# Two PSUM banks in turn for the 128 x 1024 transposes, with the small accumulator P7 moved into bank PB0

## The chip, the cores and the metric

One Trainium2 chip; the kernel runs on 8 cores at once, each with its own two of the sixteen batch rows (2 x 2048 tokens of width 1024) and a full copy of the weights. No core talks to another. The metric is device microseconds of the slowest core from the first to the last instruction, with the launch around it.

## The reference

One layer over x of shape (16, 2048, 1024): a layer norm, an additive-attention branch and a quantised feed-forward branch, both added to x.

```python
xn = layernorm(x)
q, k, v = xn @ Wq, xn @ Wk, xn @ Wv
alpha = softmax(q / 32, axis=-1);  gq = sum(q * alpha, over tokens)
p = gq * k
beta = softmax(p / 32, axis=-1);   gk = sum(p * beta, over tokens)
attn = q + (gk * v) @ Wr
# bitlinear(a, w): a rounded to 8 bits per token, w rounded to -1, 0, 1 times its mean magnitude
ffn = bitlinear(silu(bitlinear(xn, w_gate)) * bitlinear(xn, w_up), w_down)   # 1024 -> 4096 -> 1024
y = x + attn + ffn
```

## The kernel before

Each core works on 32 tiles of 128 tokens (`NT` = 32, 16 per batch row). The program is written as one list of operations per engine. Every operation names the buffers that it reads and writes (`Buf`), and from these the helper `op` works out the waits on semaphores; a buffer can have aliases, whose writers and readers are waited for too when it is written. Each engine runs its own list strictly in the order in which the operations were written down. Four stages follow each other:

- **Projections and statistics** (`p1_batch`, `stA` to `stD`, `p2_tile`, once per batch row). Per tile, `stB` normalises and rounds on VectorE (DVE) with ScalarE (ACT); `stC` transposes the normalised tile `xn16` on TensorE (PE) with eight 128 x 128 transposes into PSUM bank `PT` (L396), copies it to SBUF as `xnT_s` on ACT (L400), and multiplies it by Wq, Wk and Wv into `PA`, `PB` and `PC` (L409). `stD` reads these: ACT copies `PB` (L421) and `PC` (L425) out, DVE takes the maximum of `PA` (L430), and two matmuls into `P7` (L460) each followed by a DVE addition that reads `P7` (L464) sum up the global query. `p2_tile` does the like for the global key (L496, L500).
- **Weight rounding** (`emit_passB`): loads, ACT and DVE; two weight matrices end in SBUF, the third goes to HBM.
- **Gate and up** (`f1_head`, `f1_jj`, `f1C_pair`). Per tile, eight transposes into `PT` (L622), an ACT copy (L626), then 128 matmuls into `PB` (gate) and `PA`/`PC` (up); the product is rounded to 8 bits by a chain of ACT and DVE operations (L693 to L719) and stored.
- **Down and output** (`f2A` to `f2D`, steps `s_` of the last loop). `f2A` loads tile s+2: `z_hq` (128 x 4096, SP queue), `z_v` and `z_acc` (ACT queue). `f2B(s)` forms `z_u` on DVE (L796) and then makes five groups of eight transposes: one of `z_u` (L803) and four of `z_hq` (L814). Every group goes into the one bank `PT` and is copied out by ACT (L807, L818) before the next group may write. `f2C(s-1)` follows in PE's list: 16 matmuls with Wr into `PB` (L830) and 64 with w_down into `PA` or `PC` (L844), from the transposed tiles of the step before. `f2D(s-2)` adds the parts on DVE (L854 to L861) and stores the result.

Ahead of the last stage PE sums the rows of w_down through `P7` (L764 to L777). PSUM has eight banks of 2 KB per partition: `PA`, `PB` and `PC` take two each, `PT` one (1024 values of bf16) and `P7` one.

Of the kernel before, what the change touches and what calls it, by code (L numbers as in the profile page):

```python
# [5 lines left out]
F32 = mybir.dt.float32  # L6
BF16 = mybir.dt.bfloat16
# [6 lines left out]
D = 1024  # L14
# [89 lines left out]
def build_nc():  # L104
    nc = bass.Bass("TRN2", target_bir_lowering=False)
    pr = Prog()
    o = pr.op
# [24 lines left out]
    def sb(name, shape, dtype, off_kb, nbuf=1):  # L132
# [15 lines left out]
    ident, ident_b = sb("ident", [128, 128], BF16, 18.0)  # L148
# [42 lines left out]
    xn16_t, xn16_bl = sb("xn16", [128, 2 * D], BF16, 157.125, nbuf=2)  # L191
    xn16 = [xn16_t[:, i * D:(i + 1) * D] for i in range(2)]
    xnT_t, xnT_bl = sb("xnT_s", [128, 2 * D], BF16, 161.125, nbuf=2)
    xnT_s = [xnT_t[:, i * D:(i + 1) * D] for i in range(2)]
# [17 lines left out]
    f_xi_t, f_xi_bl = sb("f_xi", [128, 2 * D], BF16, 37.125, nbuf=2)  # L212
    f_xi = [f_xi_t[:, i * D:(i + 1) * D] for i in range(2)]
    f_xiT_t, f_xiT_bl = sb("f_xiT", [128, 2 * D], BF16, 41.125, nbuf=2)
    f_xiT = [f_xiT_t[:, i * D:(i + 1) * D] for i in range(2)]
# [12 lines left out]
    z_u, z_u_b = sb("z_u", [128, D], BF16, 57.125)  # L228
    z_uT_t, z_uT_bl = sb("z_uT", [128, 2 * D], BF16, 59.125, nbuf=2)
    z_uT = [z_uT_t[:, i * D:(i + 1) * D] for i in range(2)]  # L230
    z_a2, z_a2_b = sb("z_a2", [128, D], F32, 63.125)
    nrs_sb, nrs_sb_b = sb("nrs_sb", [1, D], F32, 125.125)
    z_hq_t, z_hq_bl = sb("z_hq", [128, 2 * I], BF16, 69.125, nbuf=2)
    z_hq = [z_hq_t[:, i * I:(i + 1) * I] for i in range(2)]
    z_hqT_t, z_hqT_bl = sb("z_hqT", [128, 2 * I], BF16, 85.125, nbuf=2)
    z_hqT = [z_hqT_t[:, i * I:(i + 1) * I] for i in range(2)]
# [6 lines left out]
    PA_h = nc.alloc_psum_tensor("PA", [128, D], F32)  # L243
    PB_h = nc.alloc_psum_tensor("PB", [128, D], F32)
    PC_h = nc.alloc_psum_tensor("PC", [128, D], F32)
    PT_h = nc.alloc_psum_tensor("PT", [128, D], BF16)
    P7_h = nc.alloc_psum_tensor("P7", [128, 512], F32)
    PA, PB, PC, PT, P7 = PA_h.ap(), PB_h.ap(), PC_h.ap(), PT_h.ap(), P7_h.ap()
    PTf = PT.bitcast(F32)
    PA_bl = [Buf("PA0"), Buf("PA1")]  # L250
    PB_bl = [Buf("PB0"), Buf("PB1")]
    PC_bl = [Buf("PC0"), Buf("PC1")]
    PT_b = Buf("PT")
    P7_b = Buf("P7")

    o("gpsimd", lambda g: g.iota(iotat[:], [[1, 128]], channel_multiplier=-1,
                                 allow_small_or_imprecise_dtypes=True),
      writes=[iotat_b])
    o("vector", lambda v: v.tensor_single_scalar(ident[:], iotat[:], 0.0, ALU.is_equal),
      reads=[iotat_b], writes=[ident_b])  # L260
# [14 lines left out]
    for w_hh, w_sbb, w_bb in [(wq_h, wq_sb, wq_sb_b), (wk_h, wk_sb, wk_sb_b),  # L275
                              (wv_h, wv_sb, wv_sb_b)]:
        for k in range(8):
# [4 lines left out]
              writes=[w_bb], dma=True)  # L282
# [107 lines left out]
    def stC(t):  # L390
        s2 = t % 2

        def tr(te):
            last = None
            for k in range(8):
                last = te.transpose(PT[:, k * 128:(k + 1) * 128],  # L396
                                    xn16[s2][:, k * 128:(k + 1) * 128], ident[:])
            return last
        o("tensor", tr, reads=[xn16_bl[s2], ident_b], writes=[PT_b])
        o("scalar", (lambda s2=s2: lambda s: s.copy(xnT_s[s2], PT[:]))(),  # L400
          reads=[PT_b], writes=[xnT_bl[s2]])

        def qkv(te):
            last = None
            for k in range(8):
                lhsT = xnT_s[s2][:, k * 128:(k + 1) * 128]
                for (ws, ps) in [(wq_sb, PA), (wk_sb, PB), (wv_sb, PC)]:
                    for h in range(2):
                        last = te.matmul(ps[:, h * 512:(h + 1) * 512], lhsT,  # L409
                                         ws[:, k * D + h * 512:k * D + (h + 1) * 512],  # L410
                                         start=(k == 0), stop=(k == 7))
            return last
        o("tensor", qkv, reads=[xnT_bl[s2], wq_sb_b, wk_sb_b, wv_sb_b],
          writes=PA_bl + PB_bl + PC_bl)
# [159 lines left out]
    for t in range(NTB):  # L574
        p2_tile(t)
    o("vector", lambda v: v.tensor_copy(gk_s[:, 0:D], gkbc[:]),
      reads=[gkbc_b], writes=[gk_s_b])
# [5 lines left out]
    for idx in range(3):  # L583
        o("vector", (lambda idx=idx: lambda v: v.reduce_sum(
            wstat[:, idx:idx + 1], wsum[:, idx * 32:(idx + 1) * 32], axis=AX.X))(),
          reads=[wsum_b], writes=[wstat_b])
    o("tensor", lambda te: te.matmul(P7[:, 0:16], ones_f[:], wstat[:, 0:16],
                                     start=True, stop=True),
      reads=[ones_b, wstat_b], writes=[P7_b])
    o("vector", lambda v: v.tensor_scalar_mul(wstat[:, 4:7], P7[:, 0:3], 1.0 / (I * D)),  # L590
      reads=[P7_b], writes=[wstat_b])
    o("vector", lambda v: v.tensor_scalar_max(wstat[:, 4:7], wstat[:, 4:7], 1e-5),
      reads=[wstat_b], writes=[wstat_b])
    o("vector", lambda v: v.reciprocal(wstat[:, 8:11], wstat[:, 4:7]),
      reads=[wstat_b], writes=[wstat_b])
    o("vector", lambda v: v.tensor_scalar_mul(wstat[:, 12:15], wstat[:, 4:7], 0.5),
      reads=[wstat_b], writes=[wstat_b])

    for t in range(NTB, NT):
# [3 lines left out]
      reads=[gkbc_b], writes=[gk_s_b])  # L603
# [12 lines left out]
    def f1_head(t):  # L616
        s2 = t % 2

        def tr(te):
            last = None  # L620
            for k in range(8):
                last = te.transpose(PT[:, k * 128:(k + 1) * 128],  # L622
                                    f_xi[s2][:, k * 128:(k + 1) * 128], ident[:])
            return last
        o("tensor", tr, reads=[f_xi_bl[s2], ident_b], writes=[PT_b])
        o("scalar", (lambda s2=s2: lambda s: s.copy(f_xiT[s2], PT[:]))(),  # L626
          reads=[PT_b], writes=[f_xiT_bl[s2]])
        o("vector", (lambda t=t: lambda v: v.tensor_scalar(
            cgv[:, t:t + 1], xinvv[:, t:t + 1], wstat[:, 12:13], None, ALU.mult))(),
          reads=[xinvv_b, wstat_b], writes=[cgv_b])  # L630
        o("vector", (lambda t=t: lambda v: v.tensor_scalar(
            cuv[:, t:t + 1], xinvv[:, t:t + 1], wstat[:, 13:14], None, ALU.mult))(),
          reads=[xinvv_b, wstat_b], writes=[cuv_b])
# [118 lines left out]
    for k in range(8):  # L752
        o("gpsimd", (lambda k=k: lambda g: g.dma_start(
            out=wr_sb[:, k * D:(k + 1) * D], in_=wr_h[k * 128:(k + 1) * 128, :]))(),
          writes=[wr_sb_b], dma=True)
    for k in range(32):
        o("sync", (lambda k=k: lambda s: s.dma_start(
            out=wdT_sb[:, k * D:(k + 1) * D], in_=swdT_h[k * 128:(k + 1) * 128, :]))(),
          reads=[swdT_b[k]], writes=[wdT_sb_b], dma=True)
# [33 lines left out]
    def f2B(t):  # L793
        s2 = t % 2
        bi = t // NTB
        o("vector", (lambda bi=bi, s2=s2: lambda v: v.tensor_tensor(  # L796
            z_u[:], gk_s[:, bi * D:(bi + 1) * D], z_v[s2], ALU.mult))(),
          reads=[gk_s_b, z_v_bl[s2]], writes=[z_u_b])

        def tru(te):  # L800
            last = None
            for k in range(8):
                last = te.transpose(PT[:, k * 128:(k + 1) * 128],  # L803
                                    z_u[:, k * 128:(k + 1) * 128], ident[:])
            return last
        o("tensor", tru, reads=[z_u_b, ident_b], writes=[PT_b])
        o("scalar", (lambda s2=s2: lambda s: s.copy(z_uT[s2], PT[:]))(),  # L807
          reads=[PT_b], writes=[z_uT_bl[s2]])
        for r in range(4):
            def trh(te, r=r, s2=s2):  # L810
                last = None
                for k in range(8):
                    c0 = r * 1024 + k * 128
                    last = te.transpose(PT[:, k * 128:(k + 1) * 128],  # L814
                                        z_hq[s2][:, c0:c0 + 128], ident[:])
                return last
            o("tensor", trh, reads=[z_hq_bl[s2], ident_b], writes=[PT_b])
            o("scalar", (lambda r=r, s2=s2: lambda s: s.copy(  # L818
                z_hqT[s2][:, r * 1024:(r + 1) * 1024], PT[:]))(),
              reads=[PT_b], writes=[z_hqT_bl[s2]])  # L820

    def f2C(t):
        s2 = t % 2
# [110 lines left out]
```

How the kernel before makes its waits and increments, by code:

```python
            def _f(eng):  # L887
                for waits, build, sem, amt in pr.items[engname]:
                    for s_, v_ in sorted(waits.items()):
                        eng.wait_ge(semh[s_], v_)
                    inst = build(eng)
                    inst.then_inc(semh[sem], amt)
                if engname == "sync":
                    for ln in DMA_LANES["DS"]:
                        if pr.counts[ln]:
                            eng.wait_ge(semh[ln], pr.counts[ln])
```

## Time and profile before

| | us |
|---|---|
| median of 2 runs (5300.12 and 5404.3) | 5352.21 |
| the profiled execution, whole | 5353.94 |
| its span on the slowest core (core 3) | 5352.4 |
| spans of the eight cores | 5290.1 to 5352.4 |
| PE busy (share of the span) | 2381.7 (44%) |
| DVE busy | 3114.3 (58%) |
| ACT busy | 2123.6 (40%) |

The shares are means over stages with different limits: DVE is busiest in the first and third stage, PE in the last, so the value of a change is read from the stage in which it lies. The page also gives the clock that TensorE was granted, as a share of 2.4 GHz; over the whole span it is 0.69 to 0.71 on every core.

### The profile page before, as it was taken

Reading aid. Unit: us, or ns where it says so; the run is one execution under the profiler, and the core shown is the slowest. Engines: PE = TensorE matmul, PEld = TensorE weight load, DVE = VectorE, ACT = ScalarE, POOL = GpSimd, SP = SyncE. Lnnn points to the kernel's source line nnn. Section 1 sums busy time; section 2 is a strip of 40 time slices with the busy share of each in tenths; the row PEclk is TensorE's granted clock in tenths of the full one; section 3 lists DMA queues with packets and bytes.
Section 4 is the critical chain, followed back from the end, with each engine's and each line's share of the span. In section 5 each row is a group of like instructions: output and inputs, shape, how many; then the busy total and the mean of one; then the engine's idle time right before and its main releaser. Section 6 shows DMA issues by size and latency. Waiting matters only on the chain.

```text
span 5352.4 us, 37434 instructions; the slowest of 8 cores (5290.1 to 5352.4 us)
## 1 busy us (share of the span) xinstructions
PE 2381.7 (44%) x10182; PEld 1035.7 (19%) x10182; DVE 3114.3 (58%) x3457; ACT 2123.6 (40%) x2306; POOL 60.4 (1%) x117
## 2 busy tenths in 40 slices
PE   1443413433200044344444444454544317888888
PEld 0111101111000012121111121121211103344443
DVE  3777657777323347777777877777777701111111
ACT  1222213333245545555655655556555501111111
POOL 1000000000000000000000000000000000000000
PEclk9666656666655577677777777666667657788887
DMA  4222203332233310000000000000000042222220
GB/s 88 77 77 67 77 0 102 105 102 93 88 114 119 102 38 20 20 20 20 10 20 20 20 20 20 10 20 20 20 20 10 16 114 81 75 85 89 89 89 34
DMA packets 89297, 296.03 MB, mean 55 GB/s; under 512 B 10240, under 2 KB 10240, under 8 KB 80896
## 3 DMA queue, kind: packets, MB, share of 16 engines
q1 hardware_dynamic: 36864, 142.62, 7.8%
q10 hardware_dynamic: 39168, 113.26, 6.3%
q0 software_dynamic: 13056, 37.76, 2.7%
q8 instruction: 83, 1.36, 0.1%
q14 instruction: 126, 1.03, 0.1%
HBM read 209.72 MB, written 92.27 MB: 56 GB/s over the span
## 4 chain that ended last, share of the span: by engine, by line
DVE 35%; PE 28%; ACT 19%; issue 10%; DMA 7%; DVEq 1%; ACTq 0%; SPq 0%; POOL 0%; POOLq 0%
ACT rA L703 10%; DVE fl L706 10%; PE PB L644 6%; DVE lh L378 6%; PE PC L647 5%; PE PA L844 5%; PE PC L844 5%; DVE lh L375 3%; PE PB L830 3%; DVE stat L665 3%; PE PT L814 2%; ACT z_hqT L818 2%; DMA wdT_sb<-swdT 2%; ACT f_g L653 2%; DVE fl L712 1%
## 5 line engine op out<-in xcount | busy, mean ns | idle before, releaser
L644 PE MATMUL PB<-wgT_sb,f_xiT 128*128 128x512 bf16 x2048 | 883.7, 431 | 1230.2 <-ACT f_g L653 1142.8
L703 ACT ACTIVATE rA<-fl,cbias 128x1024 bf16<-128x1024 f32 x512 | 588.0, 1148 | 446.7 <-DVE fl L693 283.4
L706 DVE SCALAR_TENSOR_TENSOR fl<-rA,fl 128x1024 f32<-128x1024 bf16 x512 | 627.1, 1225 | 169.5 <-ACT rA L703 169.2
L712 DVE SCALAR_TENSOR_TENSOR fl<-rB,fl 128x1024 f32<-128x1024 bf16 x512 | 624.3, 1219 | 8.8 <-ACT rB L709 4.5
L709 ACT ACTIVATE rB<-fl,cbias 128x1024 bf16<-128x1024 f32 x512 | 586.8, 1146 | 9.5 <-DVE fl L712 9.5
L644 PEld LDWEIGHTS PB<-wgT_sb,f_xiT 128*128 128x128 bf16 x2048 | 221.5, 108 | 1565.1 <-issue 1417.3
L647 PE MATMUL PC<-wuT_sb,f_xiT 128*128 128x512 bf16 x1024 | 475.8, 465 | 0.0
L647 PE MATMUL PA<-wuT_sb,f_xiT 128*128 128x512 bf16 x1024 | 402.4, 393 | 0.0
L653 ACT ACTIVATE f_g<-PB,cgv 128x512 f32<-128x512 f32 x256 | 168.0, 680 | 555.3 <-PE PC L647 543.4
L378 DVE TENSOR_TENSOR lh<-lh,lh 128x1024 f32<-128x1024 f32 x256 | 313.7, 1225 | 28.0 <-DVE lh L375 1.8
L807 ACT COPY z_uT<-PT 128x1024 bf16<-128x1024 bf16 x32 | 32.4, 1012 | 715.0 <-PE PT L803 715.0
L496 PE MATMUL P<-p_w,p_rep 128*128 128x512 bf16 x64 | 37.5, 585 | 601.1 <-DVE p_w L493 570.9
L460 PE MATMUL P<-w_s,rep_s 128*128 128x512 bf16 x64 | 37.4, 585 | 576.2 <-DVE w_s L446 539.7
L656 DVE SCALAR_TENSOR_TENSOR f_h<-PC,cuv,f_g 128x512 f32<-128x512 f32 x128 | 96.1, 750 | 318.0 <-ACT f_g L653 318.0
L409 PE MATMUL PA<-wq_sb,xnT_s 128*128 128x512 bf16 x512 | 181.1, 441 | 174.5 <-DMA wv_sb<-wv 102.0
L844 PE MATMUL PA<-wdT_sb,z_hqT 128*128 128x512 bf16 x1024 | 243.9, 403 | 0.0
L844 PE MATMUL PC<-wdT_sb,z_hqT 128*128 128x512 bf16 x1024 | 243.6, 403 | 0.0
L854 DVE TENSOR_TENSOR z_a<-z_acc,PB 128x1024 f32<-128x1024 f32 x32 | 39.1, 1221 | 344.8 <-PE PB L830 344.8
L300 ACT ACTIVATE wabs<-wf 128x1024 bf16<-128x1024 f32 x96 | 101.5, 1057 | 272.4 <-DMA wf<-wgT 95.1
L375 DVE TENSOR_SCALAR lh<-lh 128x1024 f32<-128x1024 f32 x256 | 177.6, 694 | 28.3 <-DVE lh L378 1.4
L818 ACT COPY z_hqT<-PT 128x1024 bf16<-128x1024 bf16 x128 | 129.6, 1013 | 137.6 <-PE PT L814 137.6
L814 PE MATMUL PT<-ident,z_hq 128*128 128x128 bf16 x1024 | 107.4, 268 | 159.8 <-ACT z_hqT L818 119.9
(135 smaller groups left out, 3385.6 us busy)
## 6 DMA issues: line engine op xcount, KB each, us to landing
shqT<-f_hq SPq DMA_DIRECT2D x32, 1024.0 KB, 4.5
z_hq<-shqT SPq DMA_DIRECT2D x32, 1024.0 KB, 5.6
wf<-wdT ACTq DMA_DIRECT2D x43, 512.0 KB, 3.5
wf<-wuT ACTq DMA_DIRECT2D x34, 512.0 KB, 3.5
xbuf<-x SPq DMA_DIRECT2D x32, 512.0 KB, 3.9
wf<-wgT ACTq DMA_DIRECT2D x32, 512.0 KB, 3.6
z_acc<-sacc ACTq DMA_DIRECT2D x32, 512.0 KB, 6.5
y<-z_y SPq DMA_DIRECT2D x32, 512.0 KB, 2.7
```

Source lines behind the costliest of these rows:

```text
L375: o("vector", (lambda cc=cc: lambda v: v.tensor_scalar(lh2[:], lh1[:], cc, cc, ALU.is_ge, ALU.mult))(), reads=[lh1_b], writes=[lh2_b])
L378: o("vector", lambda v: v.tensor_tensor(lh1[:], lh1[:], lh2[:], ALU.subtract), reads=[lh2_b], writes=[lh1_b])
L644: last = te.matmul(gps, lhsT, wgT_sb[:, k * I + jj * 512:k * I + (jj + 1) * 512], start=(k == 0), stop=(k == 7))
L647: last = te.matmul(ups, lhsT, wuT_sb[:, k * I + jj * 512:k * I + (jj + 1) * 512], start=(k == 0), stop=(k == 7))
L653: o("scalar", (lambda t=t, jj=jj, gps=gps: lambda s: s.activation(f_g[jj % 2], gps, AF.Silu, scale=cgv[:, t:t + 1]))(), reads=[gpb, cgv_b] ...
L703: o("scalar", (lambda j=j, scale=scale: lambda s: s.activation(rA[:], fl1[:], AF.Relu, scale=scale, bias=cbias[:, j:j + 1]))(), reads=[fl1 ...
L706: o("vector", (lambda cc=cc, op1=op1: lambda v: v.scalar_tensor_tensor(fl1[:], rA[:], cc, fl1[:], ALU.min, op1))(), reads=[rA_b], writes=[ ...
L709: o("scalar", (lambda j=j, scale=scale: lambda s: s.activation(rB[:], fl2[:], AF.Relu, scale=scale, bias=cbias[:, j:j + 1]))(), reads=[fl2 ...
L712: o("vector", (lambda cc=cc, op1=op1: lambda v: v.scalar_tensor_tensor(fl2[:], rB[:], cc, fl2[:], ALU.min, op1))(), reads=[rB_b], writes=[ ...
L814: last = te.transpose(PT[:, k * 128:(k + 1) * 128], z_hq[s2][:, c0:c0 + 128], ident[:])
L818: o("scalar", (lambda r=r, s2=s2: lambda s: s.copy(z_hqT[s2][:, r * 1024:(r + 1) * 1024], PT[:]))(), reads=[PT_b], writes=[z_hqT_bl[s2]])
L844: last = te.matmul(dps[:, h * 512:(h + 1) * 512], lhsT, wdT_sb[:, k * D + h * 512:k * D + (h + 1) * 512], start=(k == 0), stop=(k == 31))
```

## The change

`PT` grows from one bank to two. A helper `tr_pingpong` takes the place of every group of eight transposes and its copy; it uses the two halves in turn, each with a `Buf` of its own, so a group waits only for the copy of the group two before it. The count `trrot` runs on over the whole program. The eighth bank is made free by dropping `P7_h`: `P7` becomes the first half of `PB` (one bank), and `P7_b` and `PB_bl[0]` are made aliases of each other. The numbers, shapes and order of the operations on every engine stay as they were.

```diff
-    PT_h = nc.alloc_psum_tensor("PT", [128, D], BF16)
-    P7_h = nc.alloc_psum_tensor("P7", [128, 512], F32)
-    PA, PB, PC, PT, P7 = PA_h.ap(), PB_h.ap(), PC_h.ap(), PT_h.ap(), P7_h.ap()
+    PT_h = nc.alloc_psum_tensor("PT", [128, 2 * D], BF16)
+    PA, PB, PC, PT = PA_h.ap(), PB_h.ap(), PC_h.ap(), PT_h.ap()
+    P7 = PB[:, 0:512]
...
+    PTX = [PT[:, 0:D], PT[:, D:2 * D]]
     P7_b = Buf("P7")
+    PTX_bl = [Buf("PTX0"), Buf("PTX1")]
+    P7_b.aliases.append(PB_bl[0])
+    PB_bl[0].aliases.append(P7_b)
+    trrot = [0]
+
+    def tr_pingpong(src_ap, src_b, dst_ap, dst_b, src_off=0):
+        hb = trrot[0] % 2
+        trrot[0] += 1
+        buf_ap, buf_b = PTX[hb], PTX_bl[hb]
+
+        def fill(te, buf_ap=buf_ap, src_ap=src_ap, src_off=src_off):
+            last = None
+            for k in range(8):
+                last = te.transpose(buf_ap[:, k * 128:(k + 1) * 128],
+                                    src_ap[:, src_off + k * 128:src_off + (k + 1) * 128],
+                                    ident[:])
+            return last
+        o("tensor", fill, reads=[src_b, ident_b], writes=[buf_b])
+        o("scalar", (lambda buf_ap=buf_ap, dst_ap=dst_ap:
+                     lambda s: s.copy(dst_ap[:, 0:D], buf_ap[:, 0:D]))(),
+          reads=[buf_b], writes=[dst_b])
...
     def stC(t):
...
+        tr_pingpong(xn16[s2], xn16_bl[s2], xnT_s[s2], xnT_bl[s2])
...
     def f1_head(t):
...
+        tr_pingpong(f_xi[s2], f_xi_bl[s2], f_xiT[s2], f_xiT_bl[s2])
...
-        o("tensor", tru, reads=[z_u_b, ident_b], writes=[PT_b])
-        o("scalar", (lambda s2=s2: lambda s: s.copy(z_uT[s2], PT[:]))(),
-          reads=[PT_b], writes=[z_uT_bl[s2]])
+        tr_pingpong(z_u, z_u_b, z_uT[s2], z_uT_bl[s2])
         for r in range(4):
...
-            o("tensor", trh, reads=[z_hq_bl[s2], ident_b], writes=[PT_b])
-            o("scalar", (lambda r=r, s2=s2: lambda s: s.copy(
-                z_hqT[s2][:, r * 1024:(r + 1) * 1024], PT[:]))(),
-              reads=[PT_b], writes=[z_hqT_bl[s2]])
+            tr_pingpong(z_hq[s2], z_hq_bl[s2],
+                        z_hqT[s2][:, r * 1024:(r + 1) * 1024], z_hqT_bl[s2],
+                        src_off=r * 1024)
```

## Rows read from the trace of the kernel before

**Rows 1.** Spans and mean granted clock, by core; the two that the argument uses.

```profile
core 0: 5299.4 us, clock 0.701
core 3: 5352.4 us, clock 0.695
```

**Rows 2.** Three stretches, core 3: length; PE, weight-load, DVE, ACT, POOL busy; clock; DMA.

```profile
0.00:1395.00 1395.00, 487.75 (x1888) 201.92 (x1888) 970.91 (x1284) 355.69 (x593) 30.54 (x61) 0.68 0.25 77
...
1913.00:4296.00 2383.00, 1089.80 (x4352) 452.45 (x4352) 1823.34 (x1793) 1355.72 (x1314) 0.43 (x1) 0.70 0.05 18
...
4420.00:5352.00 932.00, 765.58 (x3840) 371.14 (x3840) 164.02 (x160) 162.00 (x160) 0.00 (x0) 0.81 0.21 78
```

**Rows 3.** PE's transposes by line, last stage: busy, mean ns, idle before, releasers.

```profile
L814 PE MATMUL PT<-ident,z_hq 128*128 128x128 bf16 x1024 | 107.4, 268 | 159.8 <-ACT z_hqT L818 119.9 <-ACT z_uT L807 40.0
L803 PE MATMUL PT<-ident,z_u 128*128 128x128 bf16 x256 | 21.3, 231 | 3.5 <-DVE z_u L796 2.1 <-ACT z_hqT L818 1.4
```

**Rows 4.** Timeline of one step, core 3: start, length, engine, operation, idle before.

```profile
4872.14 0.61 PE L803 MATMUL PT<-ident,z_u 128*128 128x128 bf16 x8
...
4872.84 1.01 ACT L807 COPY z_uT<-PT 128x1024 bf16<-128x1024 bf16 x1 [18.08 <-PE PT L803]
...
4875.82 0.46 PEld L814 LDWEIGHTS PT<-ident,z_hq 128*128 128x128 bf16 x8 [1.39 <-issue]
4875.85 0.61 PE L814 MATMUL PT<-ident,z_hq 128*128 128x128 bf16 x8 [1.25 <-ACT z_hqT L818]
...
4877.70 1.01 PE L814 MATMUL PT<-ident,z_hq 128*128 128x128 bf16 x8 [1.25 <-ACT z_hqT L818]
...
4880.77 5.03 PE L830 MATMUL PB<-wr_sb,z_uT 128*128 128x512 bf16 x16
...
4881.07 1.01 ACT L818 COPY z_hqT<-PT 128x1024 bf16<-128x1024 bf16 x1 [1.25 <-PE PT L814]
...
4899.45 0.61 PE L803 MATMUL PT<-ident,z_u 128*128 128x128 bf16 x8
```

**Rows 5.** Busy time and granted clock by stretch, inside single steps, core 3.

```profile
4877.40:4884.30 6.90, 5.35 (x26) 2.94 (x27) 0.00 (x0) 2.19 (x3) 0.00 (x0) 0.55 0.31 97
4884.50:4899.00 14.50, 14.50 (x69) 6.57 (x67) 2.51 (x2) 0.00 (x0) 0.00 (x0) 1.00 0.19 77
4504.00:4520.00 16.00, 16.00 (x62) 6.64 (x61) 2.34 (x2) 0.00 (x0) 0.00 (x0) 0.81 0.02 9
```

**Rows 6.** End of the chain that ended last, core 0: start, length, operation.

```profile
5258.66 4.82 PE PB L830 x16
5263.48 13.81 PE PA L844 x64
5277.29 3.45 PE PB L830 x16
```

**Rows 7.** The same chain on core 3, one step near the stage's beginning.

```profile
4534.65 16.80 PE PC L844 x64
```

**Rows 8.** Timeline, core 3: the stage's first two steps; a third group elsewhere.

```profile
4420.72 1.01 PE L803 MATMUL PT<-ident,z_u 128*128 128x128 bf16 x8 [2.14 <-DVE z_u L796]
...
4441.98 5.96 PE L830 MATMUL PB<-wr_sb,z_uT 128*128 128x512 bf16 x16
...
4705.42 0.70 PE L803 MATMUL PT<-ident,z_u 128*128 128x128 bf16 x8
...
4709.30 0.88 PE L814 MATMUL PT<-ident,z_hq 128*128 128x128 bf16 x8 [1.25 <-ACT z_hqT L818]
```

**Rows 9.** Timeline of one tile of the first stage, core 3.

```profile
946.71 0.69 DVE L464 TENSOR_TENSOR gqbc<-gqbc,P 128x512 f32<-128x512 f32 x1 [0.91 <-PE P L460]
...
949.60 1.01 PE L409 MATMUL PA<-wq_sb,xnT_s 128*128 128x512 bf16 x2 [2.21 <-ACT xnT_s L400]
...
969.32 0.99 ACT L421 CAST Kst<-PB 128x1024 bf16<-128x1024 f32 x1
...
970.21 1.01 ACT L425 CAST v16b<-PC 128x1024 bf16<-128x1024 f32 x1
```

More of the change, by code:

```diff
@@ L391, in stC @@
         s2 = t % 2
[L393 to L401, printed above, removed]
+        tr_pingpong(xn16[s2], xn16_bl[s2], xnT_s[s2], xnT_bl[s2])
         def qkv(te):
@@ L617, in f1_head @@
         s2 = t % 2
[L619 to L627, printed above, removed]
+        tr_pingpong(f_xi[s2], f_xi_bl[s2], f_xiT[s2], f_xiT_bl[s2])
         o("vector", (lambda t=t: lambda v: v.tensor_scalar(
@@ L798, in f2B @@
           reads=[gk_s_b, z_v_bl[s2]], writes=[z_u_b])
[L800 to L805, printed above, removed]
-        o("tensor", tru, reads=[z_u_b, ident_b], writes=[PT_b])
-        o("scalar", (lambda s2=s2: lambda s: s.copy(z_uT[s2], PT[:]))(),
-          reads=[PT_b], writes=[z_uT_bl[s2]])
-        for r in range(4):
[L810 to L816, printed above, removed]
-            o("tensor", trh, reads=[z_hq_bl[s2], ident_b], writes=[PT_b])
-            o("scalar", (lambda r=r, s2=s2: lambda s: s.copy(
-                z_hqT[s2][:, r * 1024:(r + 1) * 1024], PT[:]))(),
-              reads=[PT_b], writes=[z_hqT_bl[s2]])
+        tr_pingpong(z_u, z_u_b, z_uT[s2], z_uT_bl[s2])
+        for r in range(4):
+            tr_pingpong(z_hq[s2], z_hq_bl[s2],
+                        z_hqT[s2][:, r * 1024:(r + 1) * 1024], z_hqT_bl[s2],
+                        src_off=r * 1024)
     def f2C(t):
```

## The prediction

> **What bounds the kernel now.** I read the spans and clocks of the cores first [rows 1]: core 3 ends last at 5352.4 us, core 0 at 5299.4, so 53 us separate cores that do the same work. Then the busy times of the stages [rows 2]. In the first stage DVE is busy 971 of 1395 us, in the gate-and-up stage 1823 of 2383, while PE is busy less than half of either: what PE does there has room. In the last stage PE is busy 766 of 932 us and no other engine over 164, so that stage goes at PE's pace, and PE's idle time in it is time of the kernel.
>
> The lines of that stage say where PE idles [rows 3]: 159.8 us ahead of the transposes of L814, all of it waiting for ACT's copies out of `PT`. The timeline of one step shows the pattern [rows 4]: eight transposes (0.61 us), a copy by ACT (1.01), PE idle 1.25, the next eight. From the first group at 4872.14 to the matmuls with Wr at 4880.77 the transposes take 8.63 us of a step of 27.31 (4872.14 to 4899.45). The rest of the step is 16 matmuls in 4.82 us and 64 in 13.81 [rows 6].
>
> The granted clock is the other thing to see. It is 1.00 (2.4 GHz) while the 64 matmuls run and mostly 0.5 (1.2 GHz) from 4877.4 to 4884.3 [rows 5]: it falls inside the transpose phase and comes back some 3.5 us into the dense matmuls. So the last two groups take 1.01 us instead of 0.61 [rows 4], and the 16 matmuls with Wr take 4.82 us where the last step, which has no transposes ahead of it, takes 3.45 [rows 6]. On core 3 some steps also show 0.81 in the dense part [rows 5], between the two levels; there 64 matmuls take 16.80 us [rows 7], 2.99 more, and with the 16 a step is some 3.6 us longer. On core 3, 13 of the 32 steps are of that kind (from about 4500 to 4740 and from 5200 on), on core 0 none. 13 x 3.6 = 47 us is nearly all of the 53 between them.
>
> **The change part by part.** *The second bank, first and third stage.* One group per tile is issued there; the previous copy was done a whole tile earlier, so nothing waited for the bank and nothing is gained. Cost and gain 0. The cover is DVE's share in [rows 2].
>
> *P7 in PB0, first stage.* The matmuls of the next tile into `PB` must now also wait for the second addition of L464. It ends at 946.71 + 0.69 = 947.40; the matmuls start at 949.60, held by the copy of `xnT_s` [rows 9]. The wait has ended 2.2 us before it could matter. In the other direction the first P7 matmul waits for ACT's copy of `PB` (L421, done at 970.31 in [rows 9]), which precedes on ACT the exponential that feeds it. Nothing is queued behind either wait that does not already stand behind a later one. I take 0. If the cover failed, the price would be one addition and its signal, about 1 us per tile, 32 us at most, and PE has slack in that stage. The sums through `P7` before the last stage (L764 to L777) were already in series with their DVE copies: 0.
>
> *The second bank, last stage: where the time is.* The PE, ACT and DMA work stays; only the waits go. [Rows 4] give the pieces: a group takes 0.61 us, but the next one can follow after 0.46, when its eight weight loads are through; a copy starts 0.70 after its group (4872.14 to 4872.84) and takes 1.01; of the 1.25 of idle time 0.09 lie before the copy, so 0.15 behind it. Group 0 then starts at 0, group 1 at 0.46. Group 2 waits for copy 0: 0.70 + 1.01 + 0.15 = 1.86. Copies 0 and 1 stand in line on ACT; two casts from PSUM start 0.89 apart [rows 9], I use 0.92, so copy 1 runs from 1.62 to 2.63 and group 3 starts at 2.78. Copy 2 starts at 1.86 + 0.70 = 2.56 and ends at 3.57, so group 4 starts at 3.72. The matmuls with Wr follow 0.46 later, at 4.2 us. They need `z_uT` of the step before, which is long copied, so copies 3 and 4 end under them. If copies could not overlap at all (1.10 apart), it is 4.5 us. The phase falls from 8.63 to 4.2, a gain of 4.4 us per step, 30 steps: 133 us.
>
> *The first two steps* run their ten groups one after the other at 1.2 GHz, from 4420.72 to 4441.98 [rows 8], 21.3 us. With two banks two groups share one round of 1.01 + 0.09 + 1.01 + 0.15 = 2.26: the tenth starts at 9.9 and the matmuls at 10.7. Gain 10.5 us.
>
> *The clock.* If the phase is over before the clock falls, the 16 matmuls gain 4.82 - 3.45 = 1.37 us per step, 41 us in 30. In the step of [rows 4] the fall comes between 4.3 us (the third group, still 0.61, ends) and 5.6 us (the fourth starts, 1.01) after the phase began; in another step the third group, 3.9 us in, is already stretched to 0.88 [rows 8]. A phase of 4.2 us thus ends at about the earliest fall seen, and its transposes are packed closer. Bounds 0 and 41; I take three quarters, 30. The steps at 0.81 gain about the same, since their phases are the same length within 0.5 us.
>
> A rule speaks against this term. The Trainium skill, TensorE: Matmul & The Clock Gate (Part 4: PE-mode transpose), says that the full clock does not engage for transposes. The trace agrees only by half: three groups run at 0.61 us before the fall [rows 4]. By the rule I would get the third rival below, by the rows the sum here.
>
> *What comes next.* With PE's waits gone a step is 4.2 + 3.5 + 13.8, about 21.5 us, still PE. ACT has 162 / 32 = 5.1 us of work in a step and DVE 164 / 32 = 5.1 [rows 2]. The load of `z_hq` for step s+2 is issued at the end of step s's transposes as before, and has more than a step to land; the DMA share of 0.21 in [rows 2] becomes about 0.27. Neither becomes the bound.
>
> *The sum*: 133 + 10.5 + 30 = 174 us. Against the profiled execution: span 5352.4 - 174 = 5178, with the 1.5 us outside the span (5353.94 - 5352.4) 5180 us. That execution is within 2 us of the median of the two runs, 5352.21, so it stands for both.
>
> **How often 0.81 is granted** is the widest unknown, and the change may move it: the same matmuls come in a shorter time on all eight cores. A 0.81 step costs 3.8 us more than one at 1.00 after the change (2.99 for the 64 [rows 6, 7], a quarter of that for the 16). The two runs of before show its weight: 5300 is what core 0 shows without any, and 5404 is 104 us more, some 29 steps' worth (an estimate). None at all after the change: 5180 - 13 x 3.8 = 5131, or 5120 with the whole clock gain. All 32: 5180 + 19 x 3.8 = 5252. The likeliest is the share of the profiled core, 13 of 32.
>
> **The rivals.** (1) *0.81 everywhere.* For it: density rises, 18.6 us of dense matmuls per 27.3 become 17.3 per 21.5. Against it: six of eight cores held 1.00 in this stage with the dense stretches as they are. Time 5252 us, still 1.9% below 5352. The Trainium skill, the same page (Seeing it yourself), says that a kernel on all cores should budget the lower clock for sustained dense matmuls; the trace disagrees in part, with 1.00 on core 3 in [rows 5].
>
> (2) *No 0.81, clock held*: 5120 to 5131. For it: core 0 [rows 1].
>
> (3) *The clock falls early in every phase.* All groups then take 1.01 us: the phase is two rounds of 2.26 and 0.81, 5.3 us, and the 16 matmuls stay at 4.82. Gain 3.3 x 30 + 10.5 = 110, time 5244. For it: the ten groups of the first two steps stayed at 1.01 over 21 us [rows 8]. Against it: those began at 1.2 GHz.
>
> (4) *The wait does not go*: ACT's copies stretch while PE writes the neighbouring bank, so that they set the pace again. Three copies in line then make the phase, about 1.5 us beside them; at 2.3 us each instead of 1.01 it is 8.4 us, and the time some 5340. Against it: the fifth copy runs beside matmuls already and takes 1.01 [rows 4].
>
> (5) *Slower than before*: P7 in `PB` puts PE's projections behind DVE's first-stage work. It would have to delay every tile by over 174 / 32 = 5.4 us net, when the addition that is waited for ends 2.2 us early [rows 9]; from 10 us per tile, 5352 - 174 + 320 = about 5500.
>
> **How the numbers follow.** Chances: my forecast (5145 to 5215) 0.44; rival 2 0.20; rival 1 0.18; rival 3 0.10; rival 4 0.04; rival 5 0.02; the rest of 0.02 between. The range holds the forecast, rivals 2 and 3 and about half of rival 1, around 0.83: 5115 to 5247 us. About 2% is what a measurement of this kernel can tell from no change; below 5245 is faster by that. Since runs of before that show no 0.81 lie at 5300, 2% of which ends at 5194, some of my own case counts there as within 2%: faster 0.70, same 0.27, slower 0.03.
>
> **What would show it right or wrong.** In the profile after, the wait of these transposes for ACT should fall from 160 us to some 46 (0.8 + 0.3 + 0.3 us in each of 32 steps). The phase from the first group to the matmuls with Wr should be 4.2 to 4.5 us, the step 21.5 to 23 us at 1.00 and some 25.3 at 0.81. The 16 matmuls should take 3.45 us in most steps; 4.8 would be rival 3. First and third stage should keep their length within a few us, the copies their 1.01. The prediction is wrong if the granted clock in the 64 matmuls sinks to 0.81 on all cores, or if steps keep 27 us though the waits are gone.

## The result, and the profile after the change

The kernel with the change takes 5182.93 us (median of 12 executions) against 5365.5 us for the kernel before, measured beside it (median of 10). The ratio is 0.9648, with a 95% interval from 0.9573 to 0.9722: 3.5% faster. Single executions of the changed kernel lie between 5114 and 5236 us and those of the kernel before between 5298 and 5428, because in the longer ones some cores have a lower mean clock, as core 3 had with its 0.81 [rows 5]; the ratio leaves out the longest of them but not all, and the shortest of either kernel (5114 to 5121 and 5298 to 5300 us) give 0.966. The accounts below compare cores at 1.00 in the last stage.

The profiled execution takes 5115.82 us. Its spans by core, three of eight (the shortest, the longest and core 0, which is the core to hold against [rows 1]):

```profile
core 0: 5114.1 us, clock 0.719
...
core 3: 5104.7 us, clock 0.720
...
core 6: 5114.3 us, clock 0.719
```

No core ends 50 us behind the others any more. Core 0 ran at 1.00 in the dense part before and after, so its two spans can be subtracted: 5299.4 - 5114.1 = 185.3 us.

The three stretches of [rows 2], now on core 6 (length; PE, weight-load, DVE, ACT and POOL busy; granted clock; DMA share; GB/s):

```profile
0.00:1395.00 1395.00, 488.74 (x1887) 200.32 (x1887) 970.86 (x1284) 355.71 (x593) 30.99 (x61) 0.68 0.25 77
...
1913.00:4289.00 2376.00, 1056.72 (x4352) 445.30 (x4352) 1824.25 (x1794) 1358.24 (x1316) 0.53 (x1) 0.72 0.05 18
...
4412.00:5114.00 702.00, 645.89 (x3840) 327.34 (x3840) 163.46 (x159) 158.91 (x160) 0.00 (x0) 0.99 0.28 103
```

The first two have the DVE times that they had; their ends were set by hand. That the first and third stage kept their length shows on core 4, by the first and the last copy of `f_xiT` in the third stage, before and after:

```profile
L626 ACT COPY f_xiT<-PT x32: 1002/1003/1012, 1914.3 to 4148.4; 128x1024 bf16<-128x1024 bf16 x32
L275 ACT COPY f_xiT<-PT x32: 1002/1003/1012, 1913.6 to 4147.5; 128x1024 bf16<-128x1024 bf16 x32
```

The last stretch is 702 us long instead of 932, PE is busy in 646 of them, and the granted clock is 0.99 instead of 0.81. Part of that is core 3's steps at 0.81 before; core 0, which had none, is compared below. ACT's and DVE's work in it is nearly the same, 159 and 163 us instead of 162 and 164.

The transposes of that stage by line (busy, mean ns | idle before them, what ended it), to be held against [rows 3]:

```profile
L269 PE MATMUL PT<-ident,z_hq 128*128 128x128 bf16 x1024 | 81.0, 224 | 51.2 <-ACT z_hqT L275 26.5 <-ACT z_uT L275 24.7
L269 PE MATMUL PT<-ident,z_u 128*128 128x128 bf16 x256 | 20.3, 224 | 2.4 <-DVE z_u L802 2.1 <-ACT z_hqT L275 0.3
```

The wait for ACT's copies went from 159.8 to 51.2 us, and a transpose from 268 to 224 ns, because beyond the first two steps hardly one is stretched by the lower clock. The timeline of one step on core 6 (start, length, engine, operation, idle before it) answers to [rows 4]:

```profile
4702.50 0.61 PE L269 MATMUL PT<-ident,z_u 128*128 128x128 bf16 x8
...
4703.20 1.01 ACT L275 COPY z_uT<-PT 128x1024 bf16<-128x1024 bf16 x1 [17.93 <-PE PT L269]
...
4704.11 4.48 ACT L275 COPY z_hqT<-PT 128x1024 bf16<-128x1024 bf16 x4
4704.36 0.61 PE L269 MATMUL PT<-ident,z_hq 128*128 128x128 bf16 x8 [0.80 <-ACT z_uT L275]
4705.27 0.61 PE L269 MATMUL PT<-ident,z_hq 128*128 128x128 bf16 x8 [0.31 <-ACT z_hqT L275]
4706.43 0.61 PE L269 MATMUL PT<-ident,z_hq 128*128 128x128 bf16 x8 [0.55 <-ACT z_hqT L275]
4706.87 3.62 PE L820 MATMUL PB<-wr_sb,z_uT 128*128 128x512 bf16 x16
4710.33 13.98 PE L834 MATMUL PC<-wdT_sb,z_hqT 128*128 128x512 bf16 x64
4724.14 0.61 PE L269 MATMUL PT<-ident,z_u 128*128 128x128 bf16 x8
```

Three short waits (0.80, 0.31, 0.55) have taken the place of four of 1.25. The phase from the first group to the matmuls with Wr is 4706.87 - 4702.50 = 4.37 us (8.63 before), and the step is 4724.14 - 4702.50 = 21.64 us (27.31). In the same step the granted clock stays at 1.00:

```profile
4704.00:4720.00 16.00, 14.79 (x85) 7.38 (x86) 4.08 (x4) 4.17 (x5) 0.00 (x0) 1.00 0.40 149
```

**Where core 0's 185.3 us went.** From its first operation, the multiplication on DVE that forms `z_u`, to its end the last stage took 883.0 us before (4416.4 to 5299.4) and takes 705.0 now (4409.1 to 5114.1), 178.0 less. The other 7.3 us are an earlier start of the stage, which is within what cores differ by: these starts lie between 4402.8 and 4409.1 after and between 4406.2 and 4424.1 before, on the cores 0, 1, 4 and 5. Core 0's granted clock in the first stage (0 to 1395 us) was 0.66 before and is 0.68 after; cores 4 and 5, at 0.68 in both, start at 4406.2 and 4409.2 before and at 4402.8 and 4407.7 after. The 178.0 are made up of three terms: the phase, (8.63 - 4.37) x 30 = 127.8; the first two steps, 21.26 to 11.12 us = 10.1; and the 16 matmuls with Wr, which over the 32 steps add up to 114.0 us instead of 153.1, 39.1 less. Their sum is 177.0.

The chain that ended last on core 0 (start, length, operation) shows the third term, beside [rows 6]:

```profile
4943.16 3.45 PE PB L820 x16
4946.62 13.81 PE PA L834 x64
...
4964.81 5.14 PE PB L820 x16
...
4988.12 3.45 PE PB L820 x16
```

The 16 matmuls take 3.45 us in 29 steps of 32. In two the clock still falls, as in the one at 4964.81, and the first step's take 3.62.

### The profile page after: what moved, and what is told of

The parts are those of the page before. It is cut to its first block, busy times and chain, and to the rows that moved or that the text cites. A ratio compares the mean times of both kernels' runs of the same rounds, so it can differ in the third digit from the quotient of the medians.

```text
span 5114.3 us, 37467 instructions; the slowest of 8 cores (5104.7 to 5114.3 us)
## 1 busy us (share of the span) xinstructions
PE 2230.1 (44%) x10182; PEld 983.2 (19%) x10182; DVE 3114.6 (61%) x3457; ACT 2120.7 (41%) x2306; POOL 60.8 (1%) x117
## 4 chain that ended last, share of the span: by engine, by line
DVE 36%; PE 26%; ACT 19%; issue 10%; DMA 8%; DVEq 1%; ACTq 1%; SPq 0%; POOL 0%; POOLq 0%
ACT rA L709 10%; DVE fl L712 10%; PE PB L650 6%; DVE lh L400 6%; PE PC L653 6%; PE PC L834 4%; PE PA L834 4%; DVE lh L397 3%; DVE stat L671 3%; PE PB L820 2%; DMA wdT_sb<-swdT 2%; ACT f_g L659 2%; DMA wf<-wdT 1%; DVE fl L718 1%; ACT z_hqT L275 1%
## 5 line engine op out<-in xcount | busy, mean ns | idle before, releaser
L650 PE MATMUL PB<-wgT_sb,f_xiT 128*128 128x512 bf16 x2048 | 863.7, 422 | 1251.1 <-ACT f_g L659 1163.1
L653 PE MATMUL PA<-wuT_sb,f_xiT 128*128 128x512 bf16 x1024 | 389.2, 380 | 0.0
L510 PE MATMUL PB<-p_w,p_rep 128*128 128x512 bf16 x64 | 37.4, 585 | 603.9 <-DVE p_w L507 573.8
L474 PE MATMUL PB<-w_s,rep_s 128*128 128x512 bf16 x64 | 37.4, 585 | 571.4 <-DVE w_s L460 534.9
L834 PE MATMUL PA<-wdT_sb,z_hqT 128*128 128x512 bf16 x1024 | 223.6, 379 | 0.0
L834 PE MATMUL PC<-wdT_sb,z_hqT 128*128 128x512 bf16 x1024 | 223.6, 379 | 0.0
L423 PE MATMUL PB<-wk_sb,xnT_s 128*128 128x512 bf16 x512 | 177.0, 432 | 0.0
L423 PE MATMUL PC<-wv_sb,xnT_s 128*128 128x512 bf16 x512 | 173.0, 423 | 0.0
L653 PEld LDWEIGHTS PC<-wuT_sb,f_xiT 128*128 128x128 bf16 x1024 | 115.9, 113 | 164.7 <-issue 89.6
```

The lines of the kernel that those rows point to most:

```text
L423: last = te.matmul(ps[:, h * 512:(h + 1) * 512], lhsT, ws[:, k * D + h * 512:k * D + (h + 1) * 512], start=(k == 0), stop=(k == 7))
L650: last = te.matmul(gps, lhsT, wgT_sb[:, k * I + jj * 512:k * I + (jj + 1) * 512], start=(k == 0), stop=(k == 7))
L653: last = te.matmul(ups, lhsT, wuT_sb[:, k * I + jj * 512:k * I + (jj + 1) * 512], start=(k == 0), stop=(k == 7))
L834: last = te.matmul(dps[:, h * 512:(h + 1) * 512], lhsT, wdT_sb[:, k * D + h * 512:k * D + (h + 1) * 512], start=(k == 0), stop=(k == 31))
```

## The experiments

Each kernel differs from one of the two by one thing. The spans of cores that held 1.00 in the last stage are compared with 5290.1 to 5308.6 us before and 5104.7 to 5114.3 us after.

**One half for the last stage.** The changed kernel, with `P7` in `PB` and both halves in the first and third stage, but the last stage uses only the first half:

```diff
-    def tr_pingpong(src_ap, src_b, dst_ap, dst_b, src_off=0):
-        hb = trrot[0] % 2
+    def tr_pingpong(src_ap, src_b, dst_ap, dst_b, src_off=0, one=False):
+        hb = 0 if one else trrot[0] % 2
...
-        tr_pingpong(z_u, z_u_b, z_uT[s2], z_uT_bl[s2])
+        tr_pingpong(z_u, z_u_b, z_uT[s2], z_uT_bl[s2], one=True)
...
-                        src_off=r * 1024)
+                        src_off=r * 1024, one=True)
```

> All of the change except in the last stage: P7 lies in PB0 and the first and third stage use the two banks in turn, but the five groups of the last stage all use the first one. My theory (the whole gain lies in the last stage, P7 in PB costs nothing): cores whose 64 matmuls with w_down run at a granted clock of 1.00 end at 5290 to 5300 us as before, a step of the last stage stays at 27.3 us and PE idles 160 us for the copies there. Rival (the move of P7, or the two banks in the first and third stage, bring or cost something): the last stage begins clearly earlier or later than before, outside the 4408 to 4427 us that the cores of the kernel before show, and the span moves with it, by up to 32 us.

Measured: 5349.01 us, a ratio of 1.0101 (1.0071 to 1.0130). In the profiled execution that time is set by cores 6 and 7, which were granted 0.81 (5346.0 and 5347.9 us); cores 0 to 5 end at 5288.9 to 5304.8, where cores of before end. On core 0 the last stage takes 884.1 us against 883.0 before, and its transposes by line wait as long as in [rows 3]:

```profile
L269 PE MATMUL PT<-ident,z_hq 128*128 128x128 bf16 x1024 | 105.2, 265 | 159.8 <-ACT z_hqT L275 119.9 <-ACT z_uT L275 40.0
```

So the whole gain belongs to the second half in the last stage. The move of `P7` and the two halves elsewhere neither cost nor bring what these spans could show.

**The clock alone.** The kernel before, with its one bank and all its waits, but behind each of the first four groups of a step PE makes four matmuls of 512 columns into `P7`, which nobody reads:

```diff
+    def hold_clock():
+        def fl(te):
+            last = None
+            for _ in range(4):
+                last = te.matmul(P7[:], ident[:], wdT_sb[:, 0:512],
+                                 start=True, stop=True)
+            return last
+        o("tensor", fl, reads=[ident_b, wdT_sb_b], writes=[P7_b])
...
         o("tensor", tru, reads=[z_u_b, ident_b], writes=[PT_b])
+        hold_clock()
...
             o("tensor", trh, reads=[z_hq_bl[s2], ident_b], writes=[PT_b])
+            if r < 3:
+                hold_clock()
```

> The kernel before, with four matmuls of 512 columns (into P7, whose result nobody reads there) put behind each of the first four groups of transposes of a step, where PE otherwise waits for the copy; the single bank stays. My theory (the fall of the clock is a cost of its own, caused by the waits, and not by the transposes): the clock stays at 1.00 through the phase, the last two groups take 0.61 us instead of 1.01 and the 16 matmuls with Wr 3.45 instead of 4.82, so a step takes some 25.2 us instead of 27.3 and a core at 1.00 ends near 5232 instead of 5299. Rival (the transposes themselves let the clock fall, whatever PE does beside them): 4.8 us for the 16 matmuls, a step of 27.3 us or more, 5299 us or more.

Measured: 5237.58 us, a ratio of 0.9886 (0.9857 to 0.9915). More work on PE makes the kernel 1.1% faster. The timeline of a step on core 1:

```profile
4703.90 0.61 PE L812 MATMUL PT<-ident,z_u 128*128 128x128 bf16 x8
4704.35 1.03 PE L797 MATMUL P<-wdT_sb,ident 128*128 128x512 bf16 x4
...
4711.32 0.61 PE L824 MATMUL PT<-ident,z_hq 128*128 128x128 bf16 x8 [0.39 <-ACT z_hqT L830]
4711.77 3.62 PE L842 MATMUL PB<-wr_sb,z_uT 128*128 128x512 bf16 x16
...
4729.03 0.61 PE L812 MATMUL PT<-ident,z_u 128*128 128x128 bf16 x8
```

The groups still wait for the copies and the phase is still 7.87 us, but its last group takes 0.61 instead of 1.01, the 16 matmuls take 3.45 us in the chains of all 32 steps, and the step is 25.13 us. The granted clock over that phase (PE busy, second number, 6.26 of 7.80 us):

```profile
4703.90:4711.70 7.80, 6.26 (x56) 3.46 (x55) 2.63 (x3) 4.05 (x4) 0.00 (x0) 1.00 0.17 67
```

Core 1's last stage takes 813.3 us (4415.6 to 5228.9) where core 0 of before takes 883.0. The fall of the clock was thus worth some 70 us of that stage by itself, and it comes from PE standing idle, not from the length of the phase: 7.87 us pass here without it.

**The same, with transposes as the filling.** Each set of four matmuls becomes 14 transposes of 128 columns into `P7`, read as bf16:

```diff
-            for _ in range(4):
-                last = te.matmul(P7[:], ident[:], wdT_sb[:, 0:512],
-                                 start=True, stop=True)
+            for i in range(14):
+                last = te.transpose(P7t[:, (i % 8) * 128:(i % 8 + 1) * 128],
+                                    wdT_sb[:, i * 128:(i + 1) * 128], ident[:])
```

> The kernel before with e_fill's filling, but of transposes instead of matmuls: 14 transposes of 128 columns (into P7, not read) behind each of the first four groups of a step. Theory A (transposes keep the clock up as matmuls do, it falls only where PE stands idle): granted clock 1.00 through the phase, the 16 matmuls with Wr 3.45 us, a step about 25.1 us, a core at 1.00 ends near 5230 as with e_fill. Theory B (the full clock does not engage for transposes, as the Trainium skill has it in TensorE: Matmul & The Clock Gate, Part 4: PE-mode transpose): the clock falls as before or earlier, the 16 matmuls take 4.8 us, the filling itself runs slow in the last groups (1.5 us in a gap of 1.25), a step 27.3 to 28 us, the end at 5299 to 5320.

Measured: a ratio of 0.9934 (0.9785 to 1.0082), which decides nothing, since cores 4 and 5 were granted 0.81 (5289.4 and 5295.4 us). The other six cores end at 5217.2 to 5229.1, as those of the experiment before. On core 1 the last stage takes 813.7 us against 813.3, and the 16 matmuls take 3.45 us in all 32 steps. Its granted clock over one phase, which holds nothing but transposes:

```profile
4717.30:4725.10 7.80, 5.93 (x96) 5.33 (x95) 2.63 (x3) 4.05 (x4) 0.00 (x0) 1.00 0.17 68
```

Transposes hold the clock here as matmuls do. They also raise it. The stage begins at the low clock, with groups of 1.01 us, and on core 1 the third group takes 0.61, though PE has done nothing but transposes since 4404.82 and the first other matmuls of the stage come at 4423.59:

```profile
4404.82 1.01 PE L813 MATMUL PT<-ident,z_u 128*128 128x128 bf16 x8 [2.14 <-DVE z_u L806]
...
4409.42 0.61 PE L825 MATMUL PT<-ident,z_hq 128*128 128x128 bf16 x8 [0.20 <-ACT z_hqT L831]
...
4423.59 3.62 PE L843 MATMUL PB<-wr_sb,z_uT 128*128 128x512 bf16 x16
```

In the kernel before, all ten groups of the first two steps, with PE idle between them, take 1.01 us (core 0, 4417.77 to 4439.03).

**The copies made twice as long.** The changed kernel, each copy of the last stage issued twice:

```diff
-        o("scalar", (lambda buf_ap=buf_ap, dst_ap=dst_ap:
-                     lambda s: s.copy(dst_ap[:, 0:D], buf_ap[:, 0:D]))(),
-          reads=[buf_b], writes=[dst_b])
+        for _ in range(ncopy):
+            o("scalar", (lambda buf_ap=buf_ap, dst_ap=dst_ap:
+                         lambda s: s.copy(dst_ap[:, 0:D], buf_ap[:, 0:D]))(),
+              reads=[buf_b], writes=[dst_b])
...
-        tr_pingpong(z_u, z_u_b, z_uT[s2], z_uT_bl[s2])
+        tr_pingpong(z_u, z_u_b, z_uT[s2], z_uT_bl[s2], ncopy=2)
...
-                        src_off=r * 1024)
+                        src_off=r * 1024, ncopy=2)
```

> The kernel after, with every copy of the last stage done twice by ACT, so that the hand-over of a bank takes about 1.9 us instead of 1.0 and the two banks stay. My theory (hand-over of the banks sets the length of the phase, and the clock falls once the phase lasts longer than about 4 to 5.6 us): the phase from the first group to the 16 matmuls grows from 4.4 to about 7 us, the 16 matmuls take 4.8 us again instead of 3.45, a step 25.5 to 26 us, a core at 1.00 ends near 5240 us. Rival (the clock is held because the groups come closer together, not because the phase is short): the 16 matmuls stay at 3.45 us, a step 24.3 us, the end near 5200.

Measured: 5297.43 us, a ratio of 0.9996 (0.9937 to 1.0055). The whole gain is gone: cores at 1.00 end at 5286.8 to 5297.7 us, where cores of before end. The direction was expected, the size was not: the phase was put at about 7 us and the end at 5240. The timeline of a step on core 1 shows a phase of 8.03 us (4804.42 to 4812.45):

```profile
4804.42 0.61 PE L269 MATMUL PT<-ident,z_u 128*128 128x128 bf16 x8
...
4805.12 2.11 ACT L276 COPY z_uT<-PT 128x1024 bf16<-128x1024 bf16 x2 [16.35 <-PE PT L269]
...
4807.13 8.88 ACT L276 COPY z_hqT<-PT 128x1024 bf16<-128x1024 bf16 x8
...
4811.64 1.01 PE L269 MATMUL PT<-ident,z_hq 128*128 128x128 bf16 x8 [1.40 <-ACT z_hqT L276]
...
4812.45 5.59 PE L821 MATMUL PB<-wr_sb,z_uT 128*128 128x512 bf16 x16
```

Two copies into the same buffer don't overlap (2.11 us for the pair), and all eight of `z_hqT` take 8.88 us, 1.11 each. With PE idle again the clock falls in the phase, to 0.50 in this stretch:

```profile
4810.00:4816.00 6.00, 4.60 (x20) 2.15 (x18) 0.00 (x0) 5.45 (x6) 0.00 (x0) 0.50 0.35 115
```

The 16 matmuls take 5.4 us in the chain, 0.6 more than before the change, and the phase 0.6 less (8.63 before), so the step is back at 27.27 us (4804.42 to 4831.69; 27.31 before). ACT's copies set the phase as soon as they are long enough, and the second bank is worth what a copy's length allows. Before this run the fall was put down to the phase's length; the two fillings above, at 7.87 us and 1.00, leave PE's idle time as its cause.

**A buffer for each quarter of `z_hqT`.** In the changed kernel the copies of `z_hqT` start 1.16 us apart, which the chain of core 6 shows:

```profile
4790.66 1.02 ACT z_hqT L275
4791.82 1.02 ACT z_hqT L275
```

All four name the same `Buf` as the one that they write, so a copy also waits for the end of the one before it. Here each quarter has its own:

```diff
-    z_hqT_t, z_hqT_bl = sb("z_hqT", [128, 2 * I], BF16, 85.125, nbuf=2)
+    z_hqT_t, z_hqT_q = sb("z_hqT", [128, 2 * I], BF16, 85.125, nbuf=8)
...
-                        z_hqT[s2][:, r * 1024:(r + 1) * 1024], z_hqT_bl[s2],
+                        z_hqT[s2][:, r * 1024:(r + 1) * 1024], z_hqT_q[4 * s2 + r],
...
-        o("tensor", dmm, reads=[z_hqT_bl[s2], wdT_sb_b], writes=dpb)
+        o("tensor", dmm, reads=z_hqT_q[4 * s2:4 * s2 + 4] + [wdT_sb_b], writes=dpb)
```

> The kernel after with a Buf of its own for each quarter of z_hqT, so that ACT's copies of one tile no longer wait for each other's end. My theory (in the kernel after the copies start 1.16 us apart instead of 0.91 because they write one Buf, and that makes the phase 4.37 us instead of 4.2): the copies start about 0.92 us apart where their groups are ready, the phase is 4.2 us, PE's idle time ahead of the groups falls from 51 to some 46 us, the end 5 us earlier (5109 instead of 5114), too little for the ratio. Rival (ACT's spacing comes from the bank, not from the Buf): 1.16 us and 51 us stay.

Measured: 5111.55 us, a ratio of 0.9646 (0.9618 to 0.9674). The ratio does not tell it from the changed kernel's; the traces do. The transposes of the last stage by line and the copies of one step, both on core 1:

```profile
L269 PE MATMUL PT<-ident,z_hq 128*128 128x128 bf16 x1024 | 79.3, 221 | 46.0 <-ACT z_uT L275 24.9 <-ACT z_hqT L275 21.1
```

```profile
4716.74 1.01 ACT L275 COPY z_uT<-PT 128x1024 bf16<-128x1024 bf16 x1 [16.70 <-PE PT L269]
...
4717.65 3.81 ACT L275 COPY z_hqT<-PT 128x1024 bf16<-128x1024 bf16 x4
```

Four copies take 3.81 us instead of 4.48, the wait is 46.0 instead of 51.2 us, and the spans are 5098.5 to 5111.2 instead of 5104.7 to 5114.3.

**Another order instead of another bank.** The kernel before, with one bank and with `P7` where it was. PE's list is written so that behind each of the five groups of tile s comes one part of the matmuls of tile s-1: the 16 with Wr, then four times 16 with w_down. A copy then runs while PE multiplies. `gr` holds the five groups with their copies, `mm` the five parts; `f2D(s-2)` is put ahead of them:

```diff
     for s_ in range(NT + 2):
-        if s_ < NT:
-            f2B(s_)
-        if s_ >= 2:
-            f2D(s_ - 2)
-        if 1 <= s_ <= NT:
-            f2C(s_ - 1)
+        f2BC(s_ if s_ < NT else None, s_ - 1 if 1 <= s_ <= NT else None,
+             s_ - 2 if s_ >= 2 else None)
...
+        mm = [rmm_op] + [(lambda q=q: dmm_op(8 * q, 8 * q + 8)) for q in range(4)]
...
+        for i in range(5):
+            if gr:
+                gr[i]()
+            if mm:
+                mm[i]()
```

> The kernel before with its single bank and P7 in a bank of its own, but PE's order in the last stage changed: behind every group of transposes stands one part of the matmuls of the tile before (the 16 with Wr, then four parts of 16 of the 64 with w_down). My theory (what cost time was PE waiting for the copy, not the number of banks; 3.45 us of matmuls cover the 1.25 us of wait): no idle time of PE ahead of the groups beyond the first step, the clock stays up, a step takes 19.6 to 20 us, a core at 1.00 ends near 5065 us, some 50 below the kernel after. Rival (the second bank is needed, or switching between transposes and matmuls has a price of its own): steps of 21.6 us or more, 5114 us or more. If 0.81 is granted in the dense part more often, the slowest core ends up to 120 us later in either case.

Measured: 5088.46 us, a ratio of 0.9591 (0.9512 to 0.9670); all eight cores of the profiled execution end at 5043.0 to 5066.7. On core 2, the transposes by line, the starts of two steps, and half a millisecond of the last stage:

```profile
L800 PE MATMUL PT<-ident,z_hq 128*128 128x128 bf16 x1024 | 79.7, 222 | 5.0 <-ACT z_hqT L804 3.7 <-ACT z_uT L804 1.2
```

```profile
4790.92 0.61 PE L800 MATMUL PT<-ident,z_u 128*128 128x128 bf16 x8
...
4810.42 0.61 PE L800 MATMUL PT<-ident,z_u 128*128 128x128 bf16 x8
```

```profile
4500.00:5000.00 500.00, 500.00 (x3077) 257.88 (x3076) 134.78 (x129) 129.67 (x129) 0.00 (x0) 1.00 0.32 121
```

The step is 19.50 us, PE has no idle time in 500 us, and the clock is 1.00 in all of them; the other seven cores show the same clock, five of them the same 500.00 us and cores 0 and 6 496.84, with some 60 records of matmuls missing. Without a second bank this order takes away more of the wait (5.0 us left) than the change does (51.2).

**Both together.** The changed kernel with that order:

> The kernel after, with PE's order of e_order1: behind every group of transposes one part of the matmuls of the tile before, now with two banks for the groups. My theory (PE's wait for the copy is all that the second bank removes, and matmuls in the gaps remove it already): the same as e_order1, a core at 1.00 ends at 5043 to 5067 us, a step 19.5 us, no difference beyond 0.3%; the first step, which has no matmuls to put between, is the only place where two banks help, by some 5 us. Rival (the second bank also takes something else away, or P7 in PB costs something once PE is dense): a step shorter or longer by 0.5 us or more, 16 us at the end.

Measured: 5051.54 us, a ratio of 0.9527 (0.9506 to 0.9549). It is the fastest of all, clear of the change's 0.9648 by its interval. From the order alone the ratios do not separate it; the last stage does, with 634.0 to 635.4 us on the four cores without 0.81 (2 to 5) against 641.0 to 642.4. On core 3, the transposes by line and two steps 19.50 us apart:

```profile
L269 PE MATMUL PT<-ident,z_hq 128*128 128x128 bf16 x1024 | 79.6, 222 | 0.7 <-ACT z_uT L275 0.4 <-ACT z_hqT L275 0.3
```

```profile
4705.34 0.61 PE L269 MATMUL PT<-ident,z_u 128*128 128x128 bf16 x8
...
4724.84 0.61 PE L269 MATMUL PT<-ident,z_u 128*128 128x128 bf16 x8
```

The steps are alike, since in either the copies are covered; the second bank still helps in the first step, where there are no matmuls yet to cover them. On core 3, from the first group to the first matmuls with Wr, that step takes 6.22 us (4407.07 to 4413.29) against 12.21 with the order alone (4410.73 to 4422.94), and these 16 matmuls take 3.45 us against 5.11, which together is the difference of the stages.

## Why the prediction was right

The forecast was 5180 us and faster by over 2%; measured were 5182.93 and 3.5%. The closeness is in part luck. The number stood for an execution whose slowest core has 0.81 in 13 steps. The median of twelve is the mean of two executions (5176.98 and 5188.88 us) in which cores 2 and 3 have a mean clock of 0.70 where the undisturbed ones have 0.72; the next shorter one takes 5120.62, so the median stands at the edge between the two kinds. The profiled one has no 0.81 in the last stage, so it is rival 2, forecast at 5120 to 5131 and measured at 5115.82. Held against core 0, which had no 0.81 in the last stage of either kernel, a sum of 174 stands against 178.0 in that stage; the other 7.3 us lie in its start, which the forecast did not have and the change did not bring.

**The wait, 133 us forecast, 128 measured.** The mechanism was the one told: the waits go, the copies keep their 1.01 us. The step that was off is the spacing of the copies. 0.92 was taken from two casts that write different buffers, and 0.91 is right between `z_uT` and the first copy of `z_hqT`; the others start 1.16 apart, because they name one buffer. With a buffer each they start 0.91 to 0.94 apart, the phase is 4.16 us and the wait 46 us, the numbers of the forecast. So the phase became 4.37 rather than 4.2 us, inside the bound of 4.5, and the wait 51 rather than 46. The code showed this: all four copies name `z_hqT_bl[s2]` in their writes.

**The first two steps, 10.5 forecast, 10.1 measured.** On core 0 (start, length, operation, idle before) they now run from 4410.41 to 4421.53:

```profile
4410.41 1.01 PE L269 MATMUL PT<-ident,z_u 128*128 128x128 bf16 x8 [2.15 <-DVE z_u L802]
...
4421.53 3.83 PE L820 MATMUL PB<-wr_sb,z_uT 128*128 128x512 bf16 x16
```

**The clock, 30 forecast, 39 measured.** It was put at three quarters of 41, because the new phase ends at about the earliest fall seen before. In fact the clock held in 28 of the 30 phases. The argument by time since the phase began was the wrong measure: with PE's idle time filled, 7.87 us pass at 1.00. What differs is PE's idle time in a phase, which went from some 5 us (4 x 1.25) to 1.66 (0.80 + 0.31 + 0.55). The changed kernel is still near the edge. In the step that begins at 4960.27 on core 0 the phase is 4.37 us long and looks like all others, and the clock falls behind it (0.84 in this stretch):

```profile
4958.00:4969.00 11.00, 9.34 (x65) 4.94 (x63) 2.63 (x3) 4.96 (x5) 0.00 (x0) 0.84 0.39 143
```

Every core has one or two such steps, and the four that have two (0, 2, 4 and 5) have them 348 us, 16 steps, apart. What sets them apart from the others was not found. The split between wait and clock also needs a correction. The filled kernel shortens the phase from 8.63 to 7.87 without touching a wait, since its last groups are no longer stretched. So of the 4.26 us that the phase lost, 0.76 belong to the clock, 23 us over 30 steps. Of the 178 us about 62 to 70 are the clock's (39 + 23 by these terms, 70 by the filled kernel) and the rest is the wait's.

**What was put at nothing.** `P7` in `PB` and the two halves in the first and third stage cost nothing that shows: the kernel with one half for the last stage ends where before ends, and the stretches of both stages have their old length. That excludes rival 5. The step of 21.64 us is at the low end of the 21.5 to 23 forecast, ACT and DVE have 5.0 and 5.1 us of work in it (158.91 / 32 and 163.46 / 32), and the DMA share rose to 0.28 (0.27 forecast): nothing else became the bound.

**The other rivals.** Rival 3, the clock falling early in every phase, did not come: 29 steps at 3.45 us. The Trainium skill, TensorE: Matmul & The Clock Gate (Part 4: PE-mode transpose), says that the full clock does not engage for transposes. The kernel filled with transposes disagrees: 1.00 through phases of 7.87 us, 3.45 us behind every one, and in the first step a rise from groups of 1.01 to 0.61 us on transposes alone. Rival 4 did not come either, since the copies keep 1.01 us; the doubled copies show what it would have been, a phase of 8.03 us and no gain. Rival 1 asked for 0.81 on all cores from the higher density. The changed kernel spans 5114 to 5236 us over its executions, 122 us, which is what 32 steps at 0.81 were forecast to cost (32 x 3.8). But density alone does not bring it: the kernel with the other order is denser still and in its profiled execution holds 1.00 on all eight cores through 500 us. What brings 0.81 stays open.

## What to carry to other kernels

Where an engine waits in short gaps for a copy of its own output, look at its granted clock behind the gaps: here over a third of the gain was not the wait but the clock that fell in it, and it is charged to the matmuls that follow. Before giving a loop a second buffer, see whether independent work that already stands in the same list can be put between the producer and its next use: that took the wait from 160 to 5 us without another bank, where the second bank took it to 51. And when copies shall run back to back, give each target its own name, or each waits for the end of the last (1.16 us apart instead of 0.91 here).

## What the runs showed of the hardware

**Idle gaps on PE cost clock, and matmuls or transposes in them hold it.** Sixteen matmuls of 512 columns or fifty-six transposes of 128 whose results nobody reads, in every step, shorten it by 2.2 us (27.31 to 25.13 and 25.14), with the granted clock at 1.00 throughout.

**0.81 comes to pairs of cores.** In one execution of the kernel with both, over the same 250 us of the last stage, core 2 and core 7 show:

```profile
4750.00:5000.00 250.00, 250.00 (x1540) 128.97 (x1539) 67.91 (x65) 65.08 (x65) 0.00 (x0) 1.00 0.33 124
```

```profile
4750.00:5000.00 250.00, 250.00 (x1272) 120.14 (x1271) 53.34 (x51) 53.15 (x54) 0.00 (x0) 0.81 0.26 95
```

The work and its density are the same, and cores 4 and 5, of core 7's own die, show 1.00 in that stretch too. Neither dense matmuls on all cores alone nor a whole die at a time explains that. In the other profiled executions that show 0.81 it is also pairs: cores 2 and 3 (before, and with doubled copies), 4 and 5 (transposes as filling), 6 and 7 (one half for the last stage).
